# Half of the scan's drives moved from GpSimd to ScalarE and TensorE, and more of its products to GpSimd

## The chip, the cores and the metric

The kernel is one program on one core of a Trainium2 chip. The metric is the time of one execution on the device in microseconds (us). The engines carry the names of the profile: PE is TensorE (PEld its weight loads), DVE is VectorE, ACT is ScalarE, POOL is GpSimd, SP is the queue that starts the DMAs.

## What is computed

Two transformer-like layers over 8 sequences of 128 tokens of 128 channels. Layer 0 is a mixture of experts, a Mamba block in both directions, a small recurrent net and a ternary feed-forward; layer 1 is an LSTM with attention-like and expert parts. The change touches only the Mamba block, which per direction is

```python
dt = softplus(x_dbl[..., :8] @ Wdt.T + bdt)       # [B, L, 256]
Bv, Cv = x_dbl[..., 8:40], x_dbl[..., 40:]        # [B, L, 32]
def step(h, ins):                                  # h: [B, 256, 32]
    dA = exp(dt_t[..., None] * A)
    h = dA * h + (dt_t * u_t)[..., None] * B_t[:, None, :]
    y = einsum('bdn,bn->bd', h, C_t)
```

The recurrence runs over the tokens, independently for each of 256 channels and 32 states n.

## The kernel before

Channels lie on the 128 partitions (two halves h), tokens along the free dimension. The Mamba block is done in four **passes** c (two halves of the batch, HALF = 512 tokens, times two directions). A pass has 32 **steps**, one per state n; step g = 32c + n is, over a [128, 2x512] tile:

- *decay*: dA = exp(A_n dt), two activations of [128,512] by ScalarE into two PSUM banks (L947);
- *drive*: dt u B_n, one product of [128,1024] by GpSimd (L974). Row n of B is brought to all partitions by a DMA into `Brow` (L876);
- *scan*: the recurrence along the tokens, one VectorE instruction (L1018), decay from PSUM, drive from SBUF;
- *product*: h times row n of C. VectorE does it for 23 of 32 steps (`kept`, L1008), with C spread over the partitions by a TensorE matmul into one PSUM bank (`spread_c`, L901); GpSimd does 9 (`lent`, L984), with C brought by DMA into `Crow`;
- *add_y*: TensorE adds the product into y through the identity, two fp32 matmuls of 512 columns (L912).

The drives `dBu`, states `hst` and products `hC` lie in rings of 3, the decays in 2 PSUM pairs. The order on each engine is written out by hand, as loops over g. In iteration g VectorE runs scan(g), product(g-1); GpSimd drive(g+2), product(g) if lent; ScalarE decay(g+1); TensorE spread_c(g-1), add_y(g-2). Behind these each engine runs the **side work** of slot m = g mod 32: `side_pe`, `side_act`, `side_dve`, `side_pool` do, spread over the slots, the preparation of the next pass (convolution taps in slots 0 to 8, dt, B and C in 10 to 25, by GpSimd in 22 to 25: `steps`) and the output projection and layer norm of the pass before (23 to 31). The first pass is prepared inside the expert stage ahead (`moe_side`), its last slots just before the first scan. Each engine works strictly in its own order, and waits for others by semaphores, `eng.wait_ge`; `s_h` counts finished scans.

After the four passes follow 310 us of a recurrent net and an LSTM, step by step, which the change does not touch.

Of the kernel before, what the change touches and what calls it, by code (L numbers as in the profile page):

```python
# [58 lines left out]
def build(nc, pack0, pack1, conf, conb, rows, out):  # L59
    ctx = ExitStack()  # L60
    with ctx:
# [227 lines left out]
        def side_pe(eng, m, cb, cf):  # L289
            X = turn_bank(cf, m)  # L290
            if cf is not None:
# [233 lines left out]
        r0 = Router("r0")  # L525
# [3 lines left out]
        mG, mS = mid[:, 0:2, :], mid[:, 2:4, :]  # L529
        first = {th: min(j for j, u in enumerate(units) if u[0] == th) for th in range(2)}  # L530
# [299 lines left out]
        Brow = sb("Brow", [128, 4, HALF])  # L830
        Crow = sb("Crow", [128, 2, HALF])
# [29 lines left out]
        with nc.Block() as block:  # L861
            @block.sync
            def _(eng):
# [758 lines left out]
```

## Time and profile before

| | us |
|---|---|
| median of 3 runs | 830.12 (829.10 to 830.42) |
| the profiled execution | 829.65 |
| its span, first to last instruction | 827.9 |
| first scan starts | 89.3 |
| last product of the scans ends | 506.5 |
| recurrent stage starts | 519 |

The page gives, for one profiled execution, what each engine was busy with. A group of rows is named by its line of the kernel. In a timeline `x4` means four instructions merged into one row; an fp32 matmul is recorded as two loads of weights and two matmuls, so `x4` of L912 is one add_y.

### The profile page before, as it was taken

To read this page: it belongs to the slowest core of one execution; us is meant where nothing else is said; L and a number is where in the kernel's file an instruction comes from. 1 tells how busy PE (TensorE), PEld (TensorE's weight loads), DVE (VectorE), ACT (ScalarE), POOL (GpSimd) and SP (SyncE) were. 2 spreads that over 40 slices of the span, in tenths; PEclk is the share of its full clock that TensorE was granted. 3 is DMA by queue.
4 is the path that set the end of the run, shared out by engine and by line. 5 is a ranking of instruction groups with operands and counts; after the bars stand their busy time and mean duration, and the time that the engine had idled before them with its cause. 6 is when DMAs were issued, how large, how long until landed. Compare 5 with 4: busy or idle time off the path is not lost. (4 is left out here: it accounts for less than half of the span.)

```text
span 827.9 us, 12503 instructions
## 1 busy us (share of the span) xinstructions
PE 668.0 (81%) x4188; PEld 389.1 (47%) x4188; DVE 624.1 (75%) x1564; ACT 353.0 (43%) x855; POOL 489.1 (59%) x346
## 2 busy tenths in 40 slices
PE   7997688768888688888686787788899899998754
PEld 4332233223333233333222232777788888887643
DVE  3432799979999799998999995145667676676756
ACT  2426455834557445574344353233333333333221
POOL 0550899999999999999999991000113031130323
PEclk9999599999999999999999999555555555555555
DMA  9002233324333233432334320000000000000000
GB/s 366 21 0 70 88 115 108 102 74 126 107 120 102 63 120 115 118 102 62 123 100 127 101 69 0 1 2 2 2 2 6 2 5 5 2 4 2 5 5 6
DMA packets 26159, 52.81 MB, mean 64 GB/s; under 512 B 2928, under 2 KB 4080, under 8 KB 25712
## 3 DMA queue, kind: packets, MB, share of 16 engines
q1 hardware_dynamic: 26096, 52.02, 19.7%
q8 instruction: 33, 0.54, 0.3%
q14 instruction: 30, 0.25, 0.1%
HBM read 50.96 MB, written 1.05 MB: 63 GB/s over the span
## 5 line engine op out<-in xcount | busy, mean ns | idle before, releaser
L912 PE MATMUL PS<-hC,cf 128*128 128x512 f32 x512 | 257.0, 625 | 55.7 <-DVE hC L1008 29.6
L947 ACT ACTIVATE PS<-dt,Aneg 128x512 f32<-128x512 f32 x256 | 165.6, 681 | 139.1 <-DVE p L1018 91.7
L974 POOL TENSOR_TENSOR mid<-dtu,Brow 128x1024 f32<-128x1024 f32 x86 | 202.1, 2366 | 11.2 <-DVE dtu L468 11.2
L1018 DVE TENSOR_TENSOR_SCAN p<-PS,mid 128x1024 f32<-128x1024 f32 x86 | 195.6, 2281 | 13.0 <-issue 9.9
L912 PEld LDWEIGHTS PS<-hC,cf 128*128 128x128 f32 x512 | 96.2, 197 | 177.8 <-issue 82.3
L1425 PE MATMUL PS<-hp,Wh 128*128 128x8 f16 x2540 | 93.5, 170 | 31.6 <-DVE hp L1501 29.3
L1425 PEld LDWEIGHTS PS<-hp,Wh 128*128 128x128 bf16 x2540 | 84.9, 106 | 51.5 <-DVE hp L1501 47.4
L1018 DVE TENSOR_TENSOR_SCAN ring<-PS,ring 128x1024 f32<-128x1024 f32 x42 | 95.7, 2278 | 6.9 <-issue 5.3
L974 POOL TENSOR_TENSOR ring<-dtu,Brow 128x1024 f32<-128x1024 f32 x42 | 99.4, 2367 | 0.9 <-DVE ring L1018 0.9
L1460 ACT ACTIVATE gt<-PS 128x32 f32<-128x32 f32 x128 | 25.2, 197 | 128.4 <-PE PS L1425 126.9
L1329 POOL TENSOR_TENSOR tail_conv<-tail_conv,tail_pass 128x128 f32<-128x128 f32 x7 | 3.3, 465 | 125.8 <-DVE tail_pass L1294 125.8
L1381 PE MATMUL PS<-hr,p 128*128 128x8 f32 x254 | 73.3, 362 | 2.6 <-ACT hr L1467 2.5
L1008 DVE TENSOR_TENSOR hC<-p,PS 128x1024 f32<-128x1024 f32 x60 | 71.7, 1195 | 0.5 <-DVE p L1018 0.5
L1381 PEld LDWEIGHTS PS<-hr,p 128*128 128x128 f32 x254 | 63.9, 312 | 3.7 <-ACT hr L1467 3.5
L901 PE MATMUL PS<-bc,cb 96*128 96x512 bf16 x92 | 36.7, 399 | 35.1 <-DVE hC L1008 34.9
L1488 DVE SCALAR_TENSOR_TENSOR vv<-gt 128x16 f32<-128x16 f32 x128 | 22.5, 176 | 55.6 <-ACT gt L1460 54.0
L984 POOL TENSOR_TENSOR hC<-p,Crow 128x1024 f32<-128x1024 f32 x26 | 61.1, 2351 | 4.8 <-DVE p L1018 4.8
L1467 ACT ACTIVATE hr<-PS,p 128x8 f32<-128x8 f32 x128 | 34.2, 267 | 39.6 <-PE PS L1381 39.6
L901 PEld LDWEIGHTS PS<-bc,cb 96*128 96x128 bf16 x92 | 9.1, 99 | 83.4 <-DVE hC L1008 66.4
L1404 PE MATMUL PS<-x,WxLs 128*128 128x64 f32 x128 | 42.7, 438 | 0.0
L1311 POOL TENSOR_TENSOR tail_kvs<-tail_kv,dinv 128x128 f32<-128x128 f32 x7 | 3.5, 506 | 60.9 <-DVE tail_kv L1221 60.9
L1008 DVE TENSOR_TENSOR hC<-ring,PS 128x1024 f32<-128x1024 f32 x32 | 38.3, 1196 | 1.6 <-PE PS L901 1.6
(273 smaller groups left out, 971.5 us busy)
## 6 DMA issues: line engine op xcount, KB each, us to landing
Brow<-rows_bc SPq DMA_DIRECT2D x128, 256.0 KB, 3.2
Crow<-rows_bc SPq DMA_DIRECT2D x36, 256.0 KB, 3.3
p<-pack SPq DMA_DIRECT2D x1, 4133.0 KB, 17.2
cb<-conb SPq DMA_DIRECT2D x1, 1184.0 KB, 19.6
p<-pack SPq DMA_DIRECT2D x1, 1024.0 KB, 8.0
p<-pack SPq DMA_DIRECT2D x1, 528.5 KB, 3.9
rows_bc<-dtr SPq DMA_DIRECT2D x4, 128.0 KB, 2.4
y<-res SPq DMA_DIRECT2D x8, 64.0 KB, 1.6
```

Source lines behind the costliest of these rows:

```text
L901: eng.matmul(PS[:, CB, :], pick32[0:96, n * 128:(n + 1) * 128], bc3[:, c % 2, :], start=True, stop=True).then_inc(s_c, 1)
L912: eng.matmul(PS[:, YB[h], :], ident, hC[g % RING][:, h, :], start=(n == 0), stop=(n == NS - 1), skip_group_check=True).then_inc(s_y, 1)
L947: eng.activation(PS[:, AB[g % 2] + h, :], dt_[:, c % 2, h, :], ACT.Exp, scale=Aneg[:, c % 2, n + h * NS:n + h * NS + 1]).then_inc(s_da, 1)
L974: eng.tensor_tensor(dBu[g % RING], dtu[:, c % 2, :, :], Brow[:, g % 4, :].unsqueeze(1).to_broadcast([128, 2, HALF]), ALU.mult)\
L984: eng.tensor_tensor(hC[g % RING], hst[g % RING], Crow[:, j % 2, :].unsqueeze(1).to_broadcast([128, 2, HALF]), ALU.mult)\
L1008: eng.tensor_tensor(hC[g % RING], hst[g % RING], PS[:, CB, :].unsqueeze(1).to_broadcast([128, 2, HALF]), ALU.mult)\
L1018: eng.tensor_tensor_scan(flat(hst[g % RING]), flat(a), flat(dBu[g % RING]), 0.0, ALU.mult, ALU.add)\
L1381: eng.matmul(PS[:, RB[c % 2], s * B:(s + 1) * B], w("WhR"), hr[:, (t - 1) * B:t * B] if t else condT, start=False, stop=True, skip_group_c ...
L1404: eng.matmul(gates(c).rearrange("p (s g b) -> p s g b", g=G4, b=B)[:, :, g, :], WxLs[:, g * 128:(g + 1) * 128], x2[:, c * CHB:(c + 1) * CH ...
L1425: mm = eng.matmul(into(g), Wh3[:, i, g * 128:(g + 1) * 128], hp[:, (t - 1) % 2, part, :], start=False, stop=True, skip_group_check=True)
L1460: eng.activation(gt[:, t % 2, 0:G4, :], PS[:, LB[c % 2], s * G4 * B:(s + 1) * G4 * B] .rearrange("p (g b) -> p g b", b=B), ACT.Tanh, scale ...
L1467: eng.activation(hr[:, t * B:(t + 1) * B], PS[:, RB[c % 2], s * B:(s + 1) * B], ACT.Tanh, bias=w("bR")).then_inc(r_h, 1)
```

## The change

Steps g = 6, 8, ... 126 (61 of 128) are now `turned`; the other 67 are `driven` by GpSimd as before. For a turned step:

- the decay goes to SBUF, into the ring slot `dBu[g % 3]`, and no longer to PSUM;
- ScalarE makes the drive with tokens on partitions: `scale_b`, four activations Identity of [128 tokens, 256 channels] with B as the scale of each token, in iteration g-3;
- TensorE turns it back: `turn`, eight fp32 transposes of 128x128 into the PSUM pair in which the decay lay before, in iteration g-1, behind a wait for scan(g-2);
- the scan reads the decay from SBUF and the drive from PSUM.

Once per pass dt u and B have to be turned to tokens on partitions: three new side slots of TensorE and ScalarE, 12 (B), 27 and 28 (dt u). `lent` grows from 9 to 17 of 32, VectorE keeps 15. `Brow` and `Crow` get 3 buffers each (4 and 2 before). The staging tiles are weights that are no longer needed.

```diff
+                elif m == 12:
+                    eng.wait_ge(f_dtr, cf + 1)
+                    for b in range(HB):
+                        mm = eng.transpose(X[:, b * NS:(b + 1) * NS], dtr[0:NS, b * 128:(b + 1) * 128],
+                                           ident[0:NS, 0:NS])
+                    mm.then_inc(f_bt, 1)
+                elif m in (27, 28):
+                    q = m - 27
+                    if q == 0:
+                        eng.wait_ge(f_dtu, cf + 1)
...
+                    else:
+                        eng.wait_ge(f_dT, 2 * cf + 1)
+                    for b in range(2):
+                        for h in range(2):
...
+                    mm.then_inc(f_dt_t, 1)
                 elif m in (13, 14):
                     h = m - 13
+                    if h == 0:
+                        eng.wait_ge(f_bT, cf + 1)
...
-        lent = [g for g in range(ALL) if g % NS in (1, 4, 7, 9, 12, 15, 17, 24, 30)]
+        lent = [g for g in range(ALL) if g % NS in (0, 2, 4, 5, 6, 8, 10, 12, 13, 14, 16, 18, 20, 21, 24, 28, 30)]
...
+        turned = [g for g in range(6, ALL) if g % 2 == 0]
+        driven = [g for g in range(ALL) if g not in turned]
...
+                def turn(g):
+
+                    j = turned.index(g)
+                    pos(eng, s_h, g - 1)
+                    for b in range(HB):
+                        eng.wait_ge(s_st, 2 * j + b // 2 + 1)
+                        for h in range(2):
+                            mm = eng.transpose(PS[:, AB[g % 2] + h, b * 128:(b + 1) * 128],
+                                               stage[(2 * j + b // 2) % 4][:, b % 2, h * 128:(h + 1) * 128], ident)
+                    mm.then_inc(s_tu, 1)
...
                     if g - 1 in kept:
                         spread_c(g - 1)
+                    if g + 1 in turned:
+                        turn(g + 1)
                     if g >= 2:
                         add_y(g - 2)
...
+                def scale_b(g):
...
+                    pos(eng, s_tu, j - 1)
+                    for b in range(HB):
+                        ac = eng.activation(stage[(2 * j + b // 2) % 4][:, b % 2, :], dtuT[:, b, :], ACT.Identity,
+                                            scale=BT[:, c % 2, b, n:n + 1])
...
+                    if g + 3 in turned:
+                        scale_b(g + 3)
                     side_act(eng, m, *neighbours(c))
...
                 for g in range(ALL):
                     c, m = divmod(g, NS)
-                    if g + 2 < ALL:
+                    if g + 2 in driven:
                         drive(g + 2)
...
+                    a, b = (flat(dBu[g % RING]), bank) if g in turned else (bank, flat(dBu[g % RING]))
+                    eng.tensor_tensor_scan(flat(hst[g % RING]), a, b, 0.0, ALU.mult, ALU.add).then_inc(s_h, 1)
```

What stands in a row on TensorE in slots 15 to 17 of pass 0, before (L912 is add_y, L323 side work, L901 spread_c):

```order
L323 MATMUL PS<-uin_r,p 128x512 [waits front_spv]
L912 MATMUL PS<-hC,cf 128x512 [waits scan_hC]
L912 MATMUL PS<-hC,cf 128x512
L901 MATMUL PS<-bc,cb 128x512 [waits scan_hC]
L912 MATMUL PS<-hC,cf 128x512 [waits scan_hC_pool]
L912 MATMUL PS<-hC,cf 128x512
L323 MATMUL PS<-uin_r,p 128x512 [waits front_z]
```

and after, at the same place (L987 is `turn`, L972 add_y, L324 side work):

```order
L324 MATMUL PS<-uin_r,p 128x512 [waits front_spv]
L961 MATMUL PS<-bc,cb 128x512 [waits scan_hC]
L972 MATMUL PS<-hC,cf 128x512 [waits scan_hC_pool]
L972 MATMUL PS<-hC,cf 128x512
L987 MATMUL PS<-cf,p 128x128 [waits scan_staged,scan_h]
L987 MATMUL PS<-cf,p 128x128
L987 MATMUL PS<-cf,p 128x128 [waits scan_staged]
L987 MATMUL PS<-cf,p 128x128
L987 MATMUL PS<-cf,p 128x128 [waits scan_staged]
L987 MATMUL PS<-cf,p 128x128
L987 MATMUL PS<-cf,p 128x128 [waits scan_staged]
L987 MATMUL PS<-cf,p 128x128
```

Eight transposes now stand in every second iteration ahead of the add_y, and behind a wait for a scan.

GpSimd in slots 23 to 26, before (L974 drive, L984 product, L461 to L470 the side work for dt and dt u):

```order
L974 TENSOR_TENSOR mid<-dtu,Brow 128x1024 [waits scan_h,rows_b1]
L461 TENSOR_TENSOR spl<-spv,spl 128x1024 [waits front_spv,front_ln]
L974 TENSOR_TENSOR ring<-dtu,Brow 128x1024 [waits scan_h,rows_b2]
L984 TENSOR_TENSOR hC<-p,Crow 128x1024 [waits scan_y,rows_c1,scan_h]
L465 TENSOR_TENSOR dt<-spl,spq 128x1024 [waits front_rest,front_max]
L974 TENSOR_TENSOR mid<-dtu,Brow 128x1024 [waits scan_h,rows_b3]
L468 TENSOR_TENSOR dtu<-uc,dt 128x1024 [waits front_dt]
L470 MEMSET dt 128x8 [waits front_dtu]
L974 TENSOR_TENSOR mid<-dtu,Brow 128x1024 [waits scan_h,rows_b0]
```

and slots 20 to 25 after (L1067 drive, L1077 product, L493 to L504 the side work):

```order
L1077 TENSOR_TENSOR hC<-ring,Crow 128x1024 [waits scan_y,rows_c0,scan_h]
L1067 TENSOR_TENSOR ring<-dtu,Brow 128x1024 [waits scan_h,rows_b2]
L1077 TENSOR_TENSOR hC<-p,Crow 128x1024 [waits scan_y,rows_c1,scan_h]
L493 TENSOR_TENSOR spq<-spe,spq 128x1024 [waits front_q]
L1067 TENSOR_TENSOR mid<-dtu,Brow 128x1024 [waits scan_h,rows_b0]
L497 TENSOR_TENSOR spl<-spv,spl 128x1024 [waits front_spv,front_ln]
L1077 TENSOR_TENSOR hC<-p,Crow 128x1024 [waits scan_y,rows_c2,scan_h]
L501 TENSOR_TENSOR dt<-spl,spq 128x1024 [waits front_rest,front_max]
L1067 TENSOR_TENSOR mid<-dtu,Brow 128x1024 [waits scan_h,rows_b1]
L504 TENSOR_TENSOR dtu<-uc,dt 128x1024 [waits front_dt]
```

A drive per two steps has gone; the products of steps 20, 21 and 24 stand among the side work.

## Rows read from the trace of the kernel before

**Rows 1.** The page: busy time of each engine, share of the span, instructions.

```profile
PE 668.0 (81%) x4188; PEld 389.1 (47%) x4188; DVE 624.1 (75%) x1564; ACT 353.0 (43%) x855; POOL 489.1 (59%) x346
```

**Rows 2.** Window 235 to 340 us: busy of PE, PEld, DVE, ACT, POOL; clock; DMA.

```profile
235.00:340.00 105.00, 85.22 (x196) 32.75 (x196) 100.15 (x63) 58.84 (x93) 104.94 (x48) 0.98 0.33 103
```

**Rows 3.** Groups by line: out<-in, shapes, xcount | busy us, mean ns | idle before.

```profile
L1018 DVE TENSOR_TENSOR_SCAN p<-PS,mid 128x1024 f32<-128x1024 f32 x86 | 195.6, 2281 | 13.0 <-issue 9.9 <-POOL mid L974 2.4 <-ACT PS L947 0.7
...
L1008 DVE TENSOR_TENSOR hC<-p,PS 128x1024 f32<-128x1024 f32 x60 | 71.7, 1195 | 0.5 <-DVE p L1018 0.5
...
L974 POOL TENSOR_TENSOR mid<-dtu,Brow 128x1024 f32<-128x1024 f32 x86 | 202.1, 2366 | 11.2 <-DVE dtu L468 11.2
...
L984 POOL TENSOR_TENSOR hC<-p,Crow 128x1024 f32<-128x1024 f32 x26 | 61.1, 2351 | 4.8 <-DVE p L1018 4.8
...
L912 PE MATMUL PS<-hC,cf 128*128 128x512 f32 x512 | 257.0, 625 | 55.7 <-DVE hC L1008 29.6 <-POOL hC L984 20.8 <-DVE yz L1025 5.2
...
L901 PE MATMUL PS<-bc,cb 96*128 96x512 bf16 x92 | 36.7, 399 | 35.1 <-DVE hC L1008 34.9
```

**Rows 4.** Timeline of VectorE, slots 25 to 27 of pass 1: start, us, line, [idle before].

```profile
271.82 1.20 DVE L1008 TENSOR_TENSOR hC<-p,PS 128x1024 f32<-128x1024 f32 x1
...
272.93 4.47 DVE L1018 TENSOR_TENSOR_SCAN p<-PS,mid 128x1024 f32<-128x1024 f32 x2
...
281.83 2.29 DVE L1018 TENSOR_TENSOR_SCAN ring<-PS,ring 128x1024 f32<-128x1024 f32 x1 [3.32 <-issue]
```

**Rows 5.** Timeline of GpSimd, the same stretch.

```profile
274.76 2.36 POOL L984 TENSOR_TENSOR hC<-ring,Crow 128x1024 f32<-128x1024 f32 x1
...
279.39 2.35 POOL L974 TENSOR_TENSOR ring<-dtu,Brow 128x1024 f32<-128x1024 f32 x1
...
281.70 2.34 POOL L468 TENSOR_TENSOR dtu<-uc,dt 128x1024 f32<-128x1024 f32 x1
```

**Rows 6.** Timeline of TensorE, the same stretch.

```profile
269.76 0.39 PE L901 MATMUL PS<-bc,cb 96*128 96x512 bf16 x1 [0.35 <-DVE hC L1008]
...
269.99 1.88 PE L912 MATMUL PS<-hC,cf 128*128 128x512 f32 x4
...
271.71 1.02 PE L362 MATMUL PS<-yz,WoC 128*128 128x512 f32 x2
```

**Rows 7.** One line's instructions: duration ns min/median/max, first and last start us.

```profile
L662 PEld LDWEIGHTS PS<-p x4: 192/192/192, 29.9 to 30.3; 128*128 128x128 f32 x4
...
L643 PEld LDWEIGHTS PS<-p x16: 333/333/333, 5.4 to 8.6; 128*128 128x128 f32 x16
```

**Rows 8.** Timeline of TensorE late in the kernel, at granted clock 0.50.

```profile
663.67 1.20 PE L1168 MATMUL PS<-tail_gated,p 128*128 128x128 f32 x4
...
664.67 0.72 PE L1425 MATMUL PS<-hp,Wh 128*128 128x8 f16 x20
```

**Rows 9.** Groups of ScalarE, two sizes: columns as in rows 3.

```profile
L740 ACT ACTIVATE mid<-PS 128x512 f32<-128x512 f32 x20 | 11.9, 597 | 25.1 <-PE PS L682 25.1
...
L1196 ACT ACTIVATE tail_tg<-PS 128x256 f32<-128x256 f32 x8 | 3.1, 382 | 6.0 <-PE PS L1150 6.0
...
L947 ACT ACTIVATE PS<-dt,Aneg 128x512 f32<-128x512 f32 x256 | 165.6, 681 | 139.1 <-DVE p L1018 91.7 <-DVE ring L1018 43.8 <-DVE dt L470 3.3
```

**Rows 10.** Timeline around the first scan: VectorE, GpSimd, ScalarE, TensorE.

```profile
85.58 1.23 DVE L468 TENSOR_TENSOR dtu<-uc,dt 128x1024 f32<-128x1024 f32 x1
...
89.34 4.59 DVE L1018 TENSOR_TENSOR_SCAN p<-PS,mid 128x1024 f32<-128x1024 f32 x2 [2.39 <-POOL mid L974]
...
86.89 4.65 POOL L974 TENSOR_TENSOR mid<-dtu,Brow 128x1024 f32<-128x1024 f32 x2 [11.22 <-DVE dtu L468]
...
87.04 2.52 ACT L947 ACTIVATE PS<-dt,Aneg 128x512 f32<-128x512 f32 x4 [3.27 <-DVE dt L470]
...
95.19 3.75 PE L912 MATMUL PS<-hC,cf 128*128 128x512 f32 x4 [7.14 <-DVE hC L1008]
```

**Rows 11.** Timeline of VectorE at the end of the last pass.

```profile
505.33 1.22 DVE L1008 TENSOR_TENSOR hC<-p,PS 128x1024 f32<-128x1024 f32 x1 [0.50 <-DVE p L1018]
```

More of the change, by code:

```diff
@@ L262, in build @@
         f_rest, f_max = sem("front_rest"), sem("front_max")
+        f_bt, f_bT, f_dt_t, f_dT = (sem("front_" + n) for n in ("b_turned", "b_tokens", "dtu_turned", "dtu_tokens"))
         k_yz, k_o, k_sq, k_cen, k_var, k_rstd, k_n, k_fuse, k_x1 = (
@@ L370, in side_pe @@
                     i = m - 29
+                    if i == 0 and cf is not None:
+                        eng.wait_ge(f_dT, 2 * cf + 2)
                     if i == 0:
@@ L529, in build @@
         mG, mS = mid[:, 0:2, :], mid[:, 2:4, :]
+        scopes.append(ExitStack())
+        r0 = Router("r0")
+        scopes.pop().close()
         first = {th: min(j for j, u in enumerate(units) if u[0] == th) for th in range(2)}
@@ L829, in build @@
         hCs = sb("hC", [128, RING, 2, HALF])
-        Brow = sb("Brow", [128, 4, HALF])
-        Crow = sb("Crow", [128, 2, HALF])
+        BROWS, CROWS = 3, 3
+        Brow = sb("Brow", [128, BROWS, HALF])
+        Crow = sb("Crow", [128, CROWS, HALF])
+        dtuT = sb("dtuT", [128, HB, DI])
+        BT = sb("BT", [128, 2, HB, NS])
         dBu = [midway[:, 0], midway[:, 1], more[:, 0]]
@@ L834, in build, with staged, drive_done @@
         hC = [hCs[:, i] for i in range(RING)]
-        b_in = [sem(f"rows_b{i}") for i in range(4)]
-        c_in = [sem(f"rows_c{i}") for i in range(2)]
+        b_in = [sem(f"rows_b{i}") for i in range(BROWS)]
+        c_in = [sem(f"rows_c{i}") for i in range(CROWS)]
         s_c, s_da, s_dbu, s_h, s_hv, s_hp, s_y = (sem("scan_" + n) for n in ("c", "dA", "dBu", "h", "hC", "hC_pool", "y"))
-        lent = [g for g in range(ALL) if g % NS in (1, 4, 7, 9, 12, 15, 17, 24, 30)]
+        lent = [g for g in range(ALL) if g % NS in (0, 2, 4, 5, 6, 8, 10, 12, 13, 14, 16, 18, 20, 21, 24, 28, 30)]
         kept = [g for g in range(ALL) if g not in lent]
+        turned = [g for g in range(6, ALL) if g % 2 == 0]
+        driven = [g for g in range(ALL) if g not in turned]
+        stage = [w(name).rearrange("p (b i) -> p b i", i=DI) for name in ("WxL", "WhL")]
+        stage += [wrest[:, :].rearrange("p (b i) -> p b i", i=DI),
+                  p0[:, PACK0["w1"][0]:PACK0["w3"][1]].rearrange("p (b i) -> p b i", i=DI)]
+        s_st, s_tu = sem("scan_staged"), sem("scan_turned")
         def products(g):
             return sum(k <= g for k in kept), sum(k <= g for k in lent)
+        def staged(c):
+            return 2 * sum(k < NS * c for k in turned)
+        def drive_done(eng, g):
+            if g in turned:
+                eng.wait_ge(s_tu, turned.index(g) + 1)
+            else:
+                eng.wait_ge(s_dbu, driven.index(g) + 1)
         def flat(ap):
```

62 lines of the change are left out of this document (44 added, 18 removed).

## Prediction

> **What bounds the kernel now.** The page comes first [rows 1]: over the whole span no engine is full, so the stages must be read apart. The change touches only the four scan passes. They run from the first scan at 89.34 [rows 10] to the end of their last product at 505.33 + 1.22 = 506.55 [rows 11], 417.2 us. The window of 105 us from 235, about one pass, shows GpSimd busy for 104.94 and VectorE for 100.15 [rows 2]: GpSimd is the bound, VectorE close behind, TensorE (85.22) and ScalarE (58.84) have room. By count: GpSimd does 32 drives, 9 products and 4 side operations of [128,1024] per pass. One stands 2.31 us behind the other (279.39 to 281.70, [rows 5]), so 45 x 2.31 + 1.2 for a normalisation of half that size = 105.2, the pass. VectorE shows the same from the other side: in slot 27 it stood still for 3.32 us [rows 4] until the drive of that scan came, which GpSimd began at 279.39, after side work [rows 5].
>
> The prices come from start-to-start distances, since neighbours overlap in the records [rows 3]. VectorE: a product 272.93 - 271.82 = 1.11, a scan 4.47 - 2.28 = 2.19 [rows 4, 3]. Its side work is what is left of the window: 100.15 - 32 x 2.19 - 23 x 1.11 = 4.5 us, some 12 us in all since the last pass prepares none. TensorE: an add_y 271.71 - 269.99 = 1.72, one side matmul half of that, 0.86, a spread_c 0.22 (269.76 to 269.99) [rows 6].
>
> **What the change takes away and adds.**
>
> GpSimd: 128 drives become 67, 36 products become 68, the 12 side operations stay: 147 x 2.31 + 3.6 = 343 us instead of 410. It is no longer the bound over a pass.
>
> VectorE: products fall from 92 to 60. 128 x 2.19 + 60 x 1.11 + 12 = 358.9 us. A scan still reads one operand from PSUM and one from SBUF, only swapped, so I take 2.19 for both kinds. Without any stall VectorE would need 417.2 - 358.9 = 58.3 us less than now. The rest of the sum is what the stalls and the start take of that.
>
> ScalarE: `scale_b` is four activations of [128,256] per turned step. Between 512 and 256 columns lie 597 - 382 = 215 ns [rows 9], so one is the decay's 681 - 215 = 466 ns, and some 0.41 apart. Per pass 64 x 0.41 = 26 us, with two copies for dt u and a small one for B 28: 58.8 + 28 = 87 us. Room on average, not everywhere. Decays start 0.61 us apart (four in 2.52, [rows 10]). In slots 17 to 22 it has the decays (6 x 1.24), three scale_b (4.9), a table load and 11 side activations (8 us at that distance): about 20.5 us against 17 of VectorE. By the timetable of the slots scan 23 would begin 2 us late. This lies inside the GpSimd stall that follows, so I add nothing.
>
> TensorE: per turned step eight fp32 transposes of 128x128. None is in the trace. **From below**: fp32 loads of 128x128 at the fast clock stand no closer than 0.11 us (four of L662 between 29.9 and 30.3, [rows 7]). At the slow clock four pairs of load and 128-column matmul take 1.00 us from 663.67 to 664.67 [rows 8], 0.25 a pair, against 0.21 where only 8 columns move (16 from 5.4 to 8.6, [rows 7]). At double the clock that is 0.13. **From above**: load and matmul one behind the other, 0.11 + 0.11 = 0.215. I take 0.13, since the row of pairs is the nearest and shows load and matmul overlapped: 1.04 us a turn, 16.6 a pass. With 32 x 1.72 for y, 15 x 0.22, 21 side matmuls (18.1), the two small ones and 1.3 for the new slots this makes 94.7 us a pass (96.4 with the fusion). VectorE needs 70.1 + 16.7 + 4 = 90.8. **So TensorE becomes about equal to VectorE**, which the change does not say.
>
> The Trainium skill, "TensorE: Matmul & The Clock Gate", Part 4: PE-mode transpose, gives about 275 ns for one 128x128 transpose (bf16) inside a kernel; by it a turn would be 2.2 us and the estimate 18.6 us a pass higher, a rival below.
>
> DMA: 128 + 36 rows become 67 + 68. Three buffers each, and every row is asked for at least five steps ahead; no cost, hidden by over 10 us of GpSimd's own work.
>
> **Where stalls stay.** I follow a pass by slots.
>
> *Slots 20 to 27, GpSimd.* From the end of scan 20 it has in a row: product 20, drive 23, product 21, side 22, drive 25, side 23, product 24, side 24, drive 27, that is 9 x 2.31 = 20.8 us. VectorE has until scan 27: products 19, 22, 23, 25 and scans 21 to 26, 6 x 2.19 + 4 x 1.11 = 17.6. Scan 27 waits 3.2 us for its drive, as it does now (3.32). In passes 0 to 2: 9.4 us.
>
> *Slots 0 to 19, TensorE.* 20 add_y 34.4, 10 turns 10.4, 8 spreads 1.8, 15 side matmuls 12.9, B 0.4: 59.9 us. VectorE: 20 scans 43.8, 8 products 8.9, side 3.7: 56.4. TensorE takes its work in order, so a late side matmul delays the turn behind it, and the next scan waits for the turn. 3.5 us a pass, 10.5 in passes 0 to 2.
>
> *Hand-overs.* The turn of g waits for scan g-2; up to scan g lie one scan and mostly one product (3.3 us), but for g = 8 and 16 only the scan, 2.19, against 1.04 and some 0.2 for the semaphores. In slots 12 to 14 all three products are lent and TensorE, ScalarE and GpSimd wait for one another over dt and B. I take 1.5 us a pass for these, 4.5, from nothing to 4 a pass. The last pass has no preparation: 1.5. TensorE's slow first microseconds (an add_y took 3.75 at first, [rows 10]) cost 1.0.
>
> *The start.* Now the first scan waits for the first drive: dt u ready at 86.8, drive from 86.89, scan at 89.34 [rows 10]. After the change ScalarE stands behind the turn of dt u: four transposes at the slow clock 0.9 and 0.25 to ScalarE, copy 0.6; once more the same; then two decays 1.25. 86.9 + 3.5 + 1.3 = 91.7, 2.4 us later. Slot 12 inside the expert stage puts a transpose and a copy into the chain that ends there: 1.0. Together 3.4.
>
> **The sum.** VectorE 358.9 + GpSimd stall 9.4 + TensorE 10.5 + hand-overs 4.5 + 1.5 + cold 1.0 = 385.8 instead of 417.2, start +3.4: 28.0 us less. The profiled execution took 829.65 (span 827.9 and 1.75 around it), so 801.6; it lies 0.5 under the median of 830.12. I say 801.6. The recurrent stage behind runs at the low clock now, and nothing in it changes.
>
> **Rivals.**
>
> *TensorE never binds.* The two TensorE terms and the hand-overs vanish, GpSimd's stall and the start stay: 829.65 - 58.3 + 3.4 + 9.4 = 784, with 1 or 2 us left 786. For it: TensorE has slack of up to 2 us within a window before a scan waits, and small excesses drown in it. Against: 94.7 us of work in a pass of 95. Chance 0.13 for under 791.
>
> *TensorE drops to its low clock in parts.* Before the first add_y it had been idle for 7.14 us, and that add_y took 3.75 instead of 1.88 [rows 10, 6]: the low level, 1.2 GHz. In the window the clock was 0.98 [rows 2]. A stretch of 10 us of work at the low level per pass costs 5 us of TensorE, 20 in all: 821. For it: TensorE waits at scan 27 again. Against: it is busier than before everywhere else. The same page of the Trainium skill says that transposes do not count as activity for the clock; by it such stretches would be more frequent. Chance 0.12 for 812 to 828.
>
> *The transposes are not overlapped: slower than before.* At 0.215 each a turn takes 1.72 and TensorE needs 66.7 us in slots 0 to 19 and 39 to 40.7 in the rest, where 37.2 are there: 9.6 us a pass more, and 2 in the last. 801.6 + 31 = 832.5. It decides from about 0.21 us a transpose; at the page's 275 ns it would be an estimate of 855. Against it stands the row of pairs [rows 8]. Chance 0.08.
>
> **Chances and range.** 0.64 for 791 to 812, 0.13 below, 0.12 for 812 to 828, 0.03 within 0.2% (828.5 to 831.8, about what a measurement of this kernel can tell from no change), 0.08 slower. The range that holds 8 in 10 is 787 to 818. Faster 0.89, same 0.03, slower 0.08.
>
> **What would show it.** Scans begin at about 92.7 and the last product ends near 478. Passes take 98 to 99 us, the last 90. The start-to-start distance of the transposes is 0.13 (0.215 would be the slow rival). GpSimd is busy for about 87 of 98 us, and VectorE idles 3 us ahead of scan 27. VectorE's idle time elsewhere ends on a turn (TensorE), not on a drive. If it ends on decays, ScalarE was under-priced; if scans with swapped operands take longer than 2.28, each 0.1 us costs 6 us.

## The result, and the profile after

| | before | after |
|---|---|---|
| median of all runs, us | 830.22 (829.10 to 830.42) | 802.8 (802.74 to 802.99) |
| span of the profiled execution, us | 827.9 | 801.0 |

The ratio is 0.9673, 95% interval 0.9656 to 0.9690: 27 us less. The forecast was 801.6. The total came within 1.2 us, but several of the terms behind it did not; they are taken up below. A number in brackets, as [rows 1], names the rows of the kernel before that the new ones stand against.

The page after [rows 1], busy time of each engine, share of the span and instructions:

```profile
PE 702.6 (88%) x4692; PEld 443.9 (55%) x4692; DVE 589.8 (74%) x1532; ACT 452.2 (56%) x1111; POOL 424.4 (53%) x317
```

Two windows, one for the steady part of pass 1 and one for the last pass [rows 2]. The columns are busy us of PE, PEld, DVE, ACT and POOL, then the clock:

```profile
190.00:290.00 100.00, 96.30 (x335) 48.61 (x334) 93.53 (x55) 86.58 (x164) 89.01 (x41) 1.00 0.29 93
389.00:480.00 91.00, 82.52 (x273) 39.10 (x271) 86.49 (x49) 62.68 (x117) 75.01 (x33) 1.00 0.25 78
```

In pass 1 GpSimd has gone from full to 89%, TensorE to 96%, ScalarE from 58.84 of 105 us to 86.58 of 100. The clock stood at 1.00. TensorE leads this table, as forecast. That it leads does not say that scans wait for it. That is told by the groups of the scan line, first by kind [rows 3], then by what ended the idle time of VectorE before them:

```profile
L1112 DVE TENSOR_TENSOR_SCAN p<-PS,mid 128x1024 f32<-128x1024 f32 x45 | 102.5, 2282 | 16.3 <-ACT PS L1020 13.9 <-issue 2.0 <-POOL mid L1067 0.5
L1112 DVE TENSOR_TENSOR_SCAN p<-mid,PS 128x1024 f32<-128x1024 f32 x41 | 93.0, 2268 | 1.7 <-ACT mid L1020 1.6
L972 PE MATMUL PS<-hC,cf 128*128 128x512 f32 x512 | 244.8, 602 | 8.4 <-POOL hC L1077 4.6 <-DVE yz L1118 1.8 <-DVE hC L1101 1.6
```
```profile
its engine sat idle before it (us, times) until:
  ACT PS L1020: 18.9, 11
  issue: 3.6, 6
  ACT ring L1020: 1.6, 3
  ACT mid L1020: 1.6, 4
  POOL mid L1067: 0.5, 2
```

L1020 is the decay, on ScalarE: it ended 22.1 of 26.2 us, 4.69 of them ahead of the very first scan. No row of the list names `turn` (L987). A drive is named for 0.5 us only, but the 3.6 us of "issue" belong to drives too: slot 27 of three passes and slots 9 and 17 of the last one, where the drive of the scan ends just before the scan starts. TensorE's add_y (L972), which before waited 55.7 us for others [rows 3], now waits 8.4.

The same pattern stands in each of the first three passes. Here is VectorE in slots 15 to 27 of pass 1, the lines with an idle time (slot 27 before: [rows 4]):

```profile
234.17 2.29 DVE L1112 TENSOR_TENSOR_SCAN ring<-PS,ring 128x1024 f32<-128x1024 f32 x1 [1.46 <-ACT PS L1020]
236.77 2.29 DVE L1112 TENSOR_TENSOR_SCAN p<-mid,PS 128x1024 f32<-128x1024 f32 x1 [0.31 <-ACT mid L1020]
...
253.88 2.29 DVE L1112 TENSOR_TENSOR_SCAN ring<-PS,ring 128x1024 f32<-128x1024 f32 x1 [1.53 <-ACT PS L1020]
...
260.11 2.29 DVE L1112 TENSOR_TENSOR_SCAN p<-PS,mid 128x1024 f32<-128x1024 f32 x1 [1.59 <-ACT PS L1020]
...
272.88 2.29 DVE L1112 TENSOR_TENSOR_SCAN ring<-PS,ring 128x1024 f32<-128x1024 f32 x1 [0.57 <-issue]
```

These are scans 15, 16, 21, 23 and 27 of the pass. Slot 27, forecast at 3.2 us, costs 0.57. Its releaser reads "issue", but in GpSimd's timeline [rows 5] the drive of that scan starts at 270.42 and ends at 272.79, just before it. Ahead of it stands product 24 (the first row), which itself has waited for scan 24:

```profile
265.79 2.36 POOL L1077 TENSOR_TENSOR hC<-ring,Crow 128x1024 f32<-128x1024 f32 x1 [0.23 <-DVE ring L1112]
...
270.42 2.37 POOL L1067 TENSOR_TENSOR ring<-dtu,Brow 128x1024 f32<-128x1024 f32 x1
```

Slots 21 and 23, forecast at nothing, cost 3.12. The reason for the latter stands in ScalarE's timeline around slots 21 to 23. Where there is no bracket, no time was lost ahead of a row:

```profile
256.10 0.90 ACT L1035 ACTIVATE wrest<-dtuT,BT 128x256 f32<-128x256 f32 x2
256.89 0.90 ACT L1035 ACTIVATE p<-dtuT,BT 128x256 f32<-128x256 f32 x2
257.69 0.58 ACT L436 ACTIVATE bc<-PS 96x512 bf16<-96x512 f32 x1
258.17 0.72 ACT L473 ACTIVATE spl<-spe,eps 128x512 f32<-128x512 f32 x1
258.78 1.29 ACT L1020 ACTIVATE PS<-dt,Aneg 128x512 f32<-128x512 f32 x2
```

The decay of scan 23 starts at 258.78 and frees the scan at 260.11. Ahead of it stand a `scale_b` (L1035) for a later scan and two side activations. From 240 to 262 us, slots 17 to 23, ScalarE idled for 0.24 us, at one place: it is full there.

The price of a turn, in TensorE's timeline [rows 6]:

```profile
216.54 1.03 PE L987 MATMUL PS<-cf,p 128*128 128x128 f32 x8
217.41 1.88 PE L972 MATMUL PS<-hC,cf 128*128 128x512 f32 x4
```

Eight transposes take 217.41 - 216.54 = 0.87 us, 0.109 each; forecast was 1.04. One fp32 transpose is one load and one matmul in the trace. The start and the end [rows 10, 11]:

```profile
92.29 4.47 DVE L1112 TENSOR_TENSOR_SCAN p<-PS,mid 128x1024 f32<-128x1024 f32 x2 [4.69 <-ACT PS L1020]
...
476.93 1.22 DVE L1101 TENSOR_TENSOR hC<-p,PS 128x1024 f32<-128x1024 f32 x1
```

The scan passes last from 92.29 to 478.15, 385.9 us. Behind them one operation waits longer than before, though the change touches nothing there. First before (L513), then after (L549):

```profile
517.65 1.14 DVE L513 SCALAR_TENSOR_TENSOR x<-PS,bF,p 128x512 f32<-128x512 f32 x1 [1.22 <-PE PS L374]
```
```profile
490.40 1.13 DVE L549 SCALAR_TENSOR_TENSOR x<-PS,bF,p 128x512 f32<-128x512 f32 x1 [2.29 <-PE PS L399]
```

### The profile page after: what moved, and what is told of

Same layout as the page of the kernel before. It is cut to its first block and busy times, and to the rows that moved or that the text cites. A ratio compares the mean times of both kernels' runs of the same rounds, so it can differ in the third digit from the quotient of the medians.

```text
span 801.0 us, 13694 instructions
## 1 busy us (share of the span) xinstructions
PE 702.6 (88%) x4692; PEld 443.9 (55%) x4692; DVE 589.8 (74%) x1532; ACT 452.2 (56%) x1111; POOL 424.4 (53%) x317
## 5 line engine op out<-in xcount | busy, mean ns | idle before, releaser
L972 PE MATMUL PS<-hC,cf 128*128 128x512 f32 x512 | 244.8, 602 | 8.4 <-POOL hC L1077 4.6
L972 PEld LDWEIGHTS PS<-hC,cf 128*128 128x128 f32 x512 | 91.8, 190 | 101.0 <-issue 81.9
L1077 POOL TENSOR_TENSOR hC<-p,Crow 128x1024 f32<-128x1024 f32 x46 | 108.5, 2360 | 28.8 <-DVE p L1112 27.1
L1112 DVE TENSOR_TENSOR_SCAN p<-PS,mid 128x1024 f32<-128x1024 f32 x45 | 102.5, 2282 | 16.3 <-ACT PS L1020 13.9
L1067 POOL TENSOR_TENSOR mid<-dtu,Brow 128x1024 f32<-128x1024 f32 x45 | 106.1, 2359 | 11.0 <-DVE dtu L504 11.0
L1020 ACT ACTIVATE PS<-dt,Aneg 128x512 f32<-128x512 f32 x134 | 86.7, 680 | 25.1 <-DVE p L1112 15.6
L1112 DVE TENSOR_TENSOR_SCAN p<-mid,PS 128x1024 f32<-128x1024 f32 x41 | 93.0, 2268 | 1.7 <-ACT mid L1020 1.6
L1035 ACT ACTIVATE p<-dtuT,BT 128x256 f32<-128x256 f32 x184 | 79.5, 498 | 0.0
L1077 POOL TENSOR_TENSOR hC<-ring,Crow 128x1024 f32<-128x1024 f32 x22 | 52.0, 2364 | 11.3 <-DVE ring L1112 11.3
L1020 ACT ACTIVATE mid<-dt,Aneg 128x512 f32<-128x512 f32 x82 | 54.3, 711 | 0.0
L1067 POOL TENSOR_TENSOR ring<-dtu,Brow 128x1024 f32<-128x1024 f32 x22 | 51.9, 2360 | 1.8 <-DVE ring L1112 1.8
L987 PE MATMUL PS<-cf,p 128*128 128x128 f32 x368 | 50.6, 274 | 1.9 <-DVE p L1112 1.4
L987 PEld LDWEIGHTS PS<-cf,p 128*128 128x128 f32 x368 | 42.4, 141 | 16.8 <-DVE p L1112 7.3
```

What stands on the lines that cost most here:

```text
L972: eng.matmul(PS[:, YB[h], :], ident, hC[g % RING][:, h, :], start=(n == 0), stop=(n == NS - 1), skip_group_check=True).then_inc(s_y, 1)
L987: mm = eng.transpose(PS[:, AB[g % 2] + h, b * 128:(b + 1) * 128], stage[(2 * j + b // 2) % 4][:, b % 2, h * 128:(h + 1) * 128], ident)
L1020: eng.activation(dBu[g % RING][:, h, :] if g in turned else PS[:, AB[g % 2] + h, :], dt_[:, c % 2, h, :], ACT.Exp, scale=Aneg[:, c % 2, n ...
L1035: ac = eng.activation(stage[(2 * j + b // 2) % 4][:, b % 2, :], dtuT[:, b, :], ACT.Identity, scale=BT[:, c % 2, b, n:n + 1])
L1067: eng.tensor_tensor(dBu[g % RING], dtu[:, c % 2, :, :], Brow[:, i % BROWS, :].unsqueeze(1).to_broadcast([128, 2, HALF]), ALU.mult)\
L1077: eng.tensor_tensor(hC[g % RING], hst[g % RING], Crow[:, j % CROWS, :].unsqueeze(1).to_broadcast([128, 2, HALF]), ALU.mult)\
```

## The experiments

Theory S: the scans wait for ScalarE, which works in order and has too much in front of some decays. Theory T: TensorE's turns bind, as the prediction had it. Theory G: GpSimd's drive of scan 27 binds, and the waits before it cost nothing, since they would only come later. In the profiles of some runs L549 waits 1.2 us for TensorE, and in others 2.2 to 2.3, as in the profile after, and no edit touches it. The product ahead of scan 5 of pass 0 wavers as well: where no edit reaches it, scan 5 starts between 106.65 and 108.13. So differences of about 1 us between medians need not be effects of an edit, and the starts of scans, pass by pass, say more than the total. The kernel before took 829.0 to 829.4 us beside them.

### The two halves of the change

Only the products moved, every drive on GpSimd. This is the kernel before with 17 lent products and with three buffers for each kind of row; of the edit only the line of `lent` is shown:

```diff
-        lent = [g for g in range(ALL) if g % NS in (1, 4, 7, 9, 12, 15, 17, 24, 30)]
+        lent = [g for g in range(ALL) if g % NS in (0, 2, 4, 5, 6, 8, 10, 12, 13, 14, 16, 18, 20, 21, 24, 28, 30)]
```

> The kernel before, with the 17 lent products and the 3+3 row buffers of the change, but with every drive still on GpSimd. If the turned drives are what makes room for the products, GpSimd has 32 + 17 + 4 operations in a pass: 53 x 2.31 + 1.2 = 123.6 us, three times, and 49 x 2.31 = 113 in the last, 484 us instead of 410: about 903 us, with VectorE waiting for drives. If the products alone made the gain, it would be near 800 us.

Measured: 896.82 us, ratio 1.0811 (1.0789 to 1.0832), 6 us under the sum. In a window of 120 us GpSimd has no gap, and the scans (L1018 there) wait for its drives:

```profile
210.00:330.00 120.00, 90.92 (x185) 35.59 (x185) 90.57 (x52) 57.76 (x92) 119.94 (x54) 0.90 0.35 105
```
```profile
  POOL mid L974: 54.7, 30
  POOL ring L974: 25.6, 14
```

Only the drives turned: the change with the 9 lent products of before.

```diff
-        lent = [g for g in range(ALL) if g % NS in (0, 2, 4, 5, 6, 8, 10, 12, 13, 14, 16, 18, 20, 21, 24, 28, 30)]
+        lent = [g for g in range(ALL) if g % NS in (1, 4, 7, 9, 12, 15, 17, 24, 30)]
```

> The changed kernel with the 9 lent products of before: VectorE does 92 products again, 128 x 2.19 + 92 x 1.11 + 12 = 394.4 us of work. Theory: VectorE's work then covers most of the 26 us that it idles now, about 3 to 8 us are left, so the last product ends at 92.3 + 394.4 + 5 = 492 instead of 478: 815 to 820 us. If the stalls were a fixed price of the turned drives whatever VectorE has to do, they would come on top: 802.8 + 32 x 1.11 = 838 us.

Measured: 821.91, ratio 0.9907 (0.989 to 0.9923); 2 us over the range given. VectorE is the bound:

```profile
210.00:310.00 100.00, 94.70 (x330) 47.11 (x329) 97.92 (x60) 82.46 (x157) 68.44 (x31) 1.00 0.23 67
```

So 7.5 us come from the turned drives alone, and 19 more from the products that GpSimd can take because of them. Alone the products cost 67 us. The two halves do not add.

### ScalarE or TensorE

This edit and all that follow start from the change. Half of the scaling activations left out:

```diff
-                    for b in range(HB):
+                    for b in (1, 3):
                         ac = eng.activation(stage...
```

> ScalarE makes only two of the four activations of a turned drive (two of four sequences are left out, so the turned drives are partly stale); TensorE and GpSimd keep their work. ScalarE saves 0.8 us per turned step. If ScalarE's own occupancy holds the decays up in slots 18 to 23 (1.5 + 1.6 us a pass, and part of the 1.8 in slots 15 and 16), these waits go, and most of GpSimd's wait at slot 27 (now 0.6) comes forward to about 3: net -2 us a pass, 796 to 799 us. If it is TensorE that is late everywhere (my prediction's term), nothing changes: 802 to 803 us.

Half of the transposes left out:

```diff
-                        for h in range(2):
+                        for h in range(1):
                             mm = eng.transpose(PS[:, AB[g % 2] + h, b * 128:(b + 1) * 128],
```

> TensorE turns only one of the two channel halves of a turned drive (the other half is left out, its bank is stale), four transposes instead of eight: 0.43 us less per turned step, 4.3 in slots 0 to 19 of a pass. If TensorE is the bound there, the waits in slots 9 to 16 (2.5 to 2.8 us a pass) go and those at slots 21, 23 and 27 stay: 802.8 - 3 x 2.6 - 1 = 794 us. If ScalarE's occupancy is the cause of all of them, 802 to 803 us.

Measured: 800.08 (0.9646, 0.963 to 0.9663) and 800.56 (0.9651, 0.9635 to 0.9667). The waits in pass 1, first with half of the scaling, for scans 21, 23 and 27 (scan 15 waits 1.46 as before):

```profile
252.38 2.29 DVE L1112 TENSOR_TENSOR_SCAN ring<-PS,ring 128x1024 f32<-128x1024 f32 x1 [0.73 <-ACT PS L1020]
...
257.81 2.29 DVE L1112 TENSOR_TENSOR_SCAN p<-PS,mid 128x1024 f32<-128x1024 f32 x1 [0.79 <-ACT PS L1020]
...
271.60 2.29 DVE L1112 TENSOR_TENSOR_SCAN ring<-PS,ring 128x1024 f32<-128x1024 f32 x1 [1.59 <-ACT mid L1020]
```

then with half of the transposes, for scans 15, 21 and 23:

```profile
233.39 2.29 DVE L1112 TENSOR_TENSOR_SCAN ring<-PS,ring 128x1024 f32<-128x1024 f32 x1 [1.04 <-ACT PS L1020]
...
253.10 2.29 DVE L1112 TENSOR_TENSOR_SCAN ring<-PS,ring 128x1024 f32<-128x1024 f32 x1 [1.53 <-ACT PS L1020]
...
259.33 2.29 DVE L1112 TENSOR_TENSOR_SCAN p<-PS,mid 128x1024 f32<-128x1024 f32 x1 [1.59 <-ACT PS L1020]
```

Seven us less of TensorE's work per pass takes 0.42 off one wait, and leaves slots 21 and 23 as they were. The last scan starts at 473.2 instead of 474.5. T is refuted for the change as it stands. Less ScalarE halves the waits of slots 21 and 23, and S holds there; but the time won, 1.6 us a pass, comes back in part at slot 27, which grows from 0.57 to 1.59. Its releaser reads as ScalarE there, but GpSimd's timeline shows the drive of that scan ending just before it, at 271.52:

```profile
269.14 2.38 POOL L1067 TENSOR_TENSOR ring<-dtu,Brow 128x1024 f32<-128x1024 f32 x1
```

So behind S stands G. Slot 16 answers to neither, slot 15 a little to T. Half of the scaling measured 1.1 us more than the 796 to 799 that S gave for it. Half of the transposes lies between the 802 to 803 of S and the 794 of T. In both profiles L549 waits 1.22 us instead of 2.29, so about 1 us of what either median won lies there.

Every transpose done twice:

```diff
-                        for h in range(2):
+                        for h in (0, 1, 0, 1):
                             mm = eng.transpose(PS[:, AB[g % 2] + h, b * 128:(b + 1) * 128],
```

> Every transpose of a turned drive is made twice into the same place: TensorE has 8 x 0.107 = 0.86 us more per turned step, 13.8 a pass, in the same order. TensorE was busy for 96.3 of 100 us in pass 1. If TensorE is nearly full, the extra work cannot be hidden: up to 10 us a pass in passes 0 to 2 (110 of work against 98) and about 0 to 2 in the last (78 + 14 = 92 against 91): 825 to 836 us. If TensorE had real slack because ScalarE or GpSimd set the pace, under 810 us. Halving the transposes took only 1.1 us off up to the last scan, so the two together say how near the edge it stands.

Measured: 832.21, ratio 1.0036 (1.0022 to 1.005). Passes 1 and 2 grow by 10.3 and 10.9 us for 16 x 0.87 = 13.9 us of added work, and waits for TensorE appear, this one for the turn itself:

```profile
221.81 2.29 DVE L1112 TENSOR_TENSOR_SCAN p<-mid,PS 128x1024 f32<-128x1024 f32 x1 [1.32 <-PE PS L987]
```

So TensorE stands right at the edge: taking away 7 us a pass gives 0.5, adding 14 costs 10. The rival with transposes that are not overlapped, priced at 832.5 from a turn of 1.72 us, is what this run built (turns of 2 x 0.87 = 1.74), and it measured 832.2.

### The order on ScalarE

The side work put ahead of `scale_b`, except in slot 27:

```diff
-                    if g + 3 in turned:
+                    if g + 3 in turned and m == 27:
                         scale_b(g + 3)
                     side_act(eng, m, *neighbours(c))
+                    if g + 3 in turned and m != 27:
+                        scale_b(g + 3)
```

> ScalarE does the side work of a slot ahead of scale_b instead of behind it (not in slot 27), the same work. Theory (ScalarE is full in slots 18 to 23, and the next decay stands behind both): the decays come at the same time, so the waits at slots 21 and 23 stay at 1.5 and 1.6 us: 802 to 803. TensorE's wait for bc at slot 22 (1.8 us) should shrink. Rival (it is the hand-over of side work between ScalarE and TensorE that delays the scans of slots 15, 16, 21, 23): 1.6 us earlier each, 3 us a pass less, about 794.

Measured: 817.11, ratio 0.9861 (0.9845 to 0.9878). No theory had a loss of 14 us. Two rows of ScalarE's waits over the passes (who waited for whom, us in total, times, longest):

```profile
ACT dtr L431 <- PE PS L333: 7.0, 3, 2.3
ACT th L422 <- PE PS L324: 5.2, 3, 1.7
```

They stood at 2.2 and 0.7 in the change. Five side activations (L415, L422, L431, L452, L483) wait for their matmuls for 41.6 us instead of 23.9, and all that wait for one for 54.5 instead of 39.8. These matmuls are issued in the same iteration. In the order of the change the 1.6 us of `scale_b` run during that wait; put behind, they come on top of it and push back the next decays. The scans' idle time until decays to PSUM rises from 18.9 to 33.4 us.

### Which steps to turn or to lend

Products 13 and 21 given back to VectorE:

```diff
-        lent = [... (0, 2, 4, 5, 6, 8, 10, 12, 13, 14, 16, 18, 20, 21, 24, 28, 30)]
+        lent = [... (0, 2, 4, 5, 6, 8, 10, 12, 14, 16, 18, 20, 24, 28, 30)]
```

> Products 13 and 21 of each pass back on VectorE: 2 x 1.11 us more work a pass, 8.9 in all; GpSimd 2 x 2.31 less. If VectorE stands still in slots 15 and 23 anyway because others (TensorE, ScalarE) need that long, the product fills the gap: 15 falls from 1.5 to 0.4 and 23 from 1.6 to 0.5, and passes 0 to 2 stay within 0.5 us each; only the last pass takes 2.2 more: 803 to 805. If the stalls are a price of each hand-over, they stay and the kernel takes 8.9 us more: 811 to 812.

Measured: 803.6 (0.9695, 0.9679 to 0.9711), the same as the change within 1 us, though VectorE does eight products more. In passes 0 to 2 each of 1.11 us fits into a wait: slot 15 falls to 0.35 and slot 23 to 0.48, while slot 16 grows by 0.2. By the trace the last product ends 2.3 us later, for 8.9 us more of work; the median shows less, since L549 waits 1.22 here. The waits are real slack of VectorE, set by another engine.

```profile
234.62 2.29 DVE L1112 TENSOR_TENSOR_SCAN ring<-PS,ring 128x1024 f32<-128x1024 f32 x1 [0.35 <-ACT PS L1020]
```

The last pass with 20 lent products instead of 17:

```diff
+        lent = [g for g in range(ALL) if g % NS in ((0, 2, 4, 5, 6, 8, 10, 12, 13, 14, 16, 18, 20, 21, 24, 28, 30)
+                                                    if g < 3 * NS else tuple(range(0, NS, 2)) + (5, 13, 21, 29))]
```

> In the last pass, where nothing is prepared, GpSimd takes 20 products instead of 17 (all even ones, 5, 13, 21, 29): VectorE 5 products fewer? No: 15 kept become 12, 3 x 1.11 = 3.3 us less work; GpSimd 36 x 2.31 = 83.2 us in a pass of 90. If VectorE alone bounds that pass: 799.5. If GpSimd's products come too late for the ring of three, less than half of it: 801 to 803.

Measured: 803.21 (0.9683, 0.9667 to 0.9699): nothing. VectorE has 3.3 us less to do in the last pass, but it stands still there for 6.3 us instead of 2.5, and 2.27 of these are the wait of the last product for TensorE's C rows (L962). The pass takes 92.8 us instead of 92.2. The last product ends at 479.45 instead of 478.15; the other 0.7 came up in slots 3 to 5 of pass 0.

```profile
478.23 1.22 DVE L1102 TENSOR_TENSOR hC<-p,PS 128x1024 f32<-128x1024 f32 x1 [2.27 <-PE PS L962]
```

Step 22 driven by GpSimd instead of turned, and product 21 on VectorE for it, in passes 0 to 2:

```diff
-        turned = [g for g in range(6, ALL) if g % 2 == 0]
+        turned = [g for g in range(6, ALL) if g % 2 == 0 and not (g % NS == 22 and g < 3 * NS)]
-        lent = [... 18, 20, 21, 24, 28, 30)]
+        lent = [... 18, 20, 24, 28, 30) or g == 3 * NS + 21]
```

> In passes 0 to 2 step 22 is driven by GpSimd again and product 21 is back on VectorE: ScalarE has four activations less (1.6 us) in slot 19, TensorE eight transposes less, GpSimd the same count, VectorE 1.11 us more a pass. If ScalarE's occupancy in slots 18 to 22 causes the waits at slots 21 and 23 (1.5 + 1.6), the first goes and the product fills most of the second: 3.1 - 1.1 = 2 us a pass less at best, 1 us of it taken back at slot 27: 797 to 800. If those waits come from hand-overs with TensorE, VectorE's 1.11 comes on top: 806.

Measured: **796.27** (796.11 to 796.78), ratio 0.9603 (0.959 to 0.9616), the best of all, and 0.7 under the range given. It takes one `scale_b` out of the stretch in which ScalarE is full. Pass 1, the waits for scans 23 and 27 (here L1113 is the scan and L1021 the decay):

```profile
257.75 2.29 DVE L1113 TENSOR_TENSOR_SCAN p<-PS,mid 128x1024 f32<-128x1024 f32 x1 [0.52 <-ACT PS L1021]
...
270.51 2.29 DVE L1113 TENSOR_TENSOR_SCAN ring<-PS,ring 128x1024 f32<-128x1024 f32 x1 [0.56 <-issue]
```

Slot 21 has gone, slot 23 fell from 1.59 to 0.52, and slot 27 did not grow. 1.53 + 1.07 - 1.11 for the product is 1.5 us a pass; passes 1 and 2 took 96.2 and 97.2 us instead of 97.8 and 98.8. The last scan starts 3.9 us earlier (470.6), since 0.8 were lost in slots 3 to 5 of pass 0, ahead of the edit. Another 1.1 of the 6.5 is the wait at L549, which no edit touches, and some 1 us comes up over the 300 us of unchanged work behind it.

The edit does a second thing, on GpSimd. Drive 22 stands ahead of product 20, where GpSimd had waited 1.41 us for scan 20 in the change, and product 21 is gone, so the row of nine operations between scan 20 and scan 27 is one shorter. These are drive 22 and product 24 (L1068 drive, L1078 product):

```profile
249.11 2.36 POOL L1068 TENSOR_TENSOR mid<-dtu,Brow 128x1024 f32<-128x1024 f32 x1
...
263.43 2.36 POOL L1078 TENSOR_TENSOR hC<-ring,Crow 128x1024 f32<-128x1024 f32 x1 [0.38 <-DVE ring L1113]
```

Product 24 still waits for scan 24, now 0.38 us, so the 0.56 of slot 27 are what the three operations behind scan 24 (product 24, side work, drive 27) leave. With half of the scaling product 24 waited for nothing, the whole row of nine was binding, and slot 27 grew. The gain of this run is therefore ScalarE's relief and GpSimd's shorter row together. Half of the scaling, which relieves ScalarE alone, had won 0.57 us of passes 1 and 2 each, against 1.6 here; a shorter row alone was not tried.

Step 16 driven as well, and product 13 kept, in passes 0 to 2, beside the edit for step 22:

```diff
+        turned = [g for g in range(6, ALL) if g % 2 == 0 and not (g % NS in (16, 22) and g < 3 * NS)]
+        lent = [... 12, 14, 16, 18, 20, 24, 28, 30) or g in (3 * NS + 13, 3 * NS + 21)]
```

> The same exchange once more, on top of step 22 driven and 21 kept: in passes 0 to 2 step 16 is driven by GpSimd and product 13 is back on VectorE. It takes eight transposes (0.86 us) from TensorE in slot 15 and 1.6 us from ScalarE in slot 13, and gives VectorE 1.11 us. If TensorE's fullness in slots 12 to 15 causes the waits at slots 15 and 16 (1.5 + 0.3 us), they go, and 0.3 to 0.7 us a pass remain as gain: 794 to 796 us. Half of the transposes alone took only 0.4 of them, half of scale_b none; if the cause is the add_y and side matmuls that stand there in both kernels, VectorE only fills the time: 796 to 797 us.

Measured: 798.05 (0.9623, 0.961 to 0.9636), no gain, and 1 us above the upper of the two ranges; L549 waits 2.25 us in it. The last scan starts at 470.3, 0.3 us earlier, and even that comes from slots 3 to 5 of pass 0: passes 1 and 2 took 0.2 us longer each. Product 13 fills the wait of slot 15, which is 0.35 now. What scan 15 waits for is not in a `scale_b`. In the profile of the change ScalarE and TensorE stand there so:

```profile
231.68 0.69 ACT L452 ACTIVATE spl<-PS,p 128x512 f32<-128x512 f32 x1 [0.51 <-PE PS L371]
...
232.83 1.30 ACT L1020 ACTIVATE PS<-dt,Aneg 128x512 f32<-128x512 f32 x2
```
```profile
227.97 1.09 PE L987 MATMUL PS<-cf,p 128*128 128x128 f32 x8
228.90 1.88 PE L972 MATMUL PS<-hC,cf 128*128 128x512 f32 x4
230.62 1.02 PE L371 MATMUL PS<-dtr,p 72*128 72x512 f32 x2
```

ScalarE waits for the dt matmul (L371), which stands behind a turn and an add_y, and the decay of scan 15 behind that. In the run without step 16's turn ScalarE had less in front, and the wait rose by what it had saved:

```profile
230.25 0.69 ACT L452 ACTIVATE spl<-PS,p 128x512 f32<-128x512 f32 x1 [2.11 <-PE PS L371]
```

L452 starts 1.43 us earlier than in the change, and so does scan 15 (232.74 against 234.17): nothing more than the lead of that pass. This is TensorE's one place, and it agrees with the 0.42 that half of the transposes gave. Moving L371 forward was not tried, so how much of slot 15 it is stays open.

### The start

The decays of steps 0 and 1 ahead of the copies of dt u on ScalarE; on TensorE the turn of dt u moved to just before step 0. The part on ScalarE:

```diff
                 decay(0, 0)
                 decay(0, 1)
+                decay(1, 0)
+                decay(1, 1)
+                side_act(eng, 27, None, 0)
+                side_act(eng, 28, None, 0)
```

> The turn of dt u for the first pass is moved behind the decays of steps 0 and 1 on ScalarE. If the late first scan (92.3 us, 2.0 of the 3.0 us later than before come from the two copies ahead of the first decay) goes through to the end, scan 0 starts at 90.3 and the kernel takes 2.0 us less, 800.8. If GpSimd's drives 2 to 5 and products 0 and 2 set the pace up to step 5 (87.6 + 8 x 2.31 = 106.1, scan 5 starts at 106.9 now), only 0.8 comes through: 802.

Measured: 802.74 (0.9684, 0.9671 to 0.9697): nothing, against 2 us if the late start went through and 0.8 if GpSimd set the pace. The first scan moved from 92.29 to 90.08, but scan 5 only from 106.93 to 106.74 (L1121 is the scan, L1076 the drive, L1025 the decay):

```profile
90.08 4.60 DVE L1121 TENSOR_TENSOR_SCAN p<-PS,mid 128x1024 f32<-128x1024 f32 x2 [2.39 <-POOL mid L1076]
...
99.30 4.60 DVE L1121 TENSOR_TENSOR_SCAN p<-PS,mid 128x1024 f32<-128x1024 f32 x2 [1.20 <-POOL mid L1076]
...
106.74 2.29 DVE L1121 TENSOR_TENSOR_SCAN ring<-PS,ring 128x1024 f32<-128x1024 f32 x1 [0.44 <-ACT PS L1025]
```

Steps 0 to 5 are all driven by GpSimd, and its drives (L1076) set the pace until then.

Both edits, this one and the one for step 22:

> Both edits of the two kernels above. They act 60 us apart, so they should add: e10's time less e8's gain, 796 to 799 us; this would be faster than the change and than the kernel before.

Measured: 796.96 (0.961, 0.9597 to 0.9623), the same as with step 22 alone. The first scan is at 90.27, and scan 32 at 188.60 against 188.64.

## Why the prediction was right, and where it was not

**VectorE's work: right.** 358.9 us were forecast. The passes lasted 385.9, of which VectorE idled 22.9 by its timeline. Of the other 363.0 about 2.8 are lost overlap, since each of some 28 scans or operations behind a wait takes 2.29 from start to end where one behind another costs 2.19. That leaves 360.2. Scans with swapped operands took 2268 ns in the group, not more than 2282.

**The change of bound: right.** GpSimd over 98 us is busy for 87, as forecast, and the first half alone (896.8) shows how hard it would bind without the turned drives. Passes took 97.1, 97.8 and 98.8 us (98 to 99 forecast), the last one 92.2 (90 forecast), and the last product ended at 478.15 (478): here the last pass, 2 us too long, and the others, 2 us too short, made up for one another.

**"So I add nothing" for ScalarE in slots 17 to 22: wrong.** The prediction had found 2 us there and laid them inside GpSimd's stall behind. They are 3.12 us a pass (slots 21 and 23), 9.4 in all. That they lie inside the later stall was right, and wrong was where the bill stands: GpSimd used those 3.1 us to come forward. Per pass 3.2 - 3.12 and the 0.48 that GpSimd itself then waits for scans 21 and 24 give the 0.57 of slot 27. So **the term of slot 27 came as 3 x 0.57 = 1.7 us**; the sum had 9.4 for it, where 3 x 3.2 is 9.6. The two terms together are 11.1 against 9.4. With step 22 driven the time was to be had, since GpSimd's row was shorter too and slot 27 did not grow; with half of the scaling left out, it grew by 1.0.

**"TensorE 10.5" in slots 0 to 19: wrong in kind.** I had put 94.7 us of work into a pass of 98 as 3.5 us of waits. With half of the transposes taken away only 1.3 us of the passes went. What stands there are decays (slots 15 and 16, 1.8 us a pass), the one of slot 15 behind a side activation that waits for its matmul. Slots 9 and 10 add about 0.95. Together 2.7 us a pass, 8.2 in passes 0 to 2, where 10.5 for TensorE and 4.5 for hand-overs stood. "Idle time ends on a turn" held for no wait. "If it ends on decays, ScalarE was under-priced" is what came, for the most part. It was under-priced less in its rate (`scale_b` 0.40 apart, 0.41 forecast) than in its order: beside the 0.24 us of idle time in slots 17 to 23 stand waits of 3.4 and 3.2 us for a matmul in slots 3 and 8 of the same pass.

**A transpose at 0.13 us: 0.109 measured.** The lower bound was the true one. The 16.6 us of turns a pass were 13.9. The prediction had set the sixteen loads between 5.4 and 8.6 us beside the pairs at 663.67 as if both stood at the slow clock; the granted clock reads 1.00 for the former and 0.50 for the latter. The 0.13 is half of the pairs' 0.25 and does not hang on it. TensorE's busy time came out at 96.3 of 100 all the same, but it does not measure how near the engine is to binding. With half of the transposes, 7 us less in a pass, it fell by 3.9 only, and the time of the pass by 0.5:

```profile
190.00:290.00 100.00, 92.36 (x273) 41.93 (x272) 94.02 (x56) 87.16 (x165) 89.41 (x41) 1.00 0.29 93
```

**The rival at 275 ns a transpose.** The Trainium skill, "TensorE: Matmul & The Clock Gate", Part 4: PE-mode transpose, gives about 275 ns for one 128x128 transpose, in bf16. The trace agrees with it as the length of a record: those of L987 last 272 ns, in fp32. But eight of them stand 0.109 us apart, so as a price for a row of transposes it would be 2.5 times too high, and the 855 us estimated from it did not come. The same page of the Trainium skill says that transposes do not count as activity for the clock in the same way. The granted clock was 1.00 from 190 us to the end of the passes: here, where each eight transposes stand among matmuls, no effect of it can be seen.

**The start: +3.4 forecast, 3.0 measured** (92.29 against 89.34). Its size was right, but it is not what the change pays: of 2.2 us taken away at the first scan 0.2 were left by scan 5.

**Hand-overs and cold clock, 4.5 + 1.5 + 1.0:** the first pass has 1.1 us that the others do not have (slots 5 and 8; that the low clock causes them is not shown), and the last pass has 2.5 in three waits, two of them for a drive; the 4.5 are counted above.

**What was luck.** The idle terms missed by -7.7 (slot 27), +9.4 (slots 21 and 23), -6.8 (TensorE and hand-overs) and +1.1 (last pass and start of the first). Their sum, 26.9 forecast and 22.9 measured, differs by 4.0, and 2.8 of lost overlap and 1.3 more of VectorE's own work, which no term foresaw, fill that up. The scans ended within 0.4 us of 506.55 - 28.0. What the total missed lies behind them: 322.9 us from there to the end instead of 321.4, 1.07 of it the wait at L549.

The rivals: TensorE never binding (784 to 786) was nearly right about TensorE (half of its turns were worth 1.3 us) and wrong about the time, since waits for ScalarE and GpSimd took its place. In passes 1 to 3 the low clock did not occur. The slow transposes did not occur, and their price was right.

## What to carry to other kernels

An engine's busy share says that it might bind; who binds is read from what ends the idle time of the engine that sets the end, and tried by taking away half of the suspect's work and by doubling it. Where two waits lie one behind the other, write the bill for both: the first gives the second's engine time, and a cure for one is worth only what the other leaves. On an engine that works in order, price places and not sums: filler work in front of an operation that has to wait was free here as far as it fitted into the wait, and behind it it was not (14 us).

## What the runs showed of the hardware

- An fp32 transpose of 128x128 is one load and one matmul record of 141 and 272 ns; eight in a row stood 0.109 us apart.
- ScalarE wrote the decay to SBUF in 711 ns and to PSUM in 680, the same [128,512].
- A scan with its first operand in SBUF and its second in PSUM took 2268 ns, the other way round 2282.
- With nearly twice as many products on it GpSimd took as long for each as before: 2360 ns against 2351, 2.3 from start to start in both kernels.
